# Moving the loads of the bottom ring from GpSimd's DMA queue to SyncE's, ahead of the loads of the top ring

**Trace summary.** The page is one execution under the profiler, slowest core; times in us unless marked ns, Lnnn a source line. Parts: engine busy times, 40 slices in busy tenths (PEclk is TensorE's granted clock), DMA queues, the critical chain, the costliest instruction groups (busy, mean ns, idle before and its releaser), DMA issues.

```text
span 6919.2 us, 151745 instructions
## 1 busy us (share of the span) xinstructions
PE 5293.0 (76%) x67376; PEld 2028.2 (29%) x67376; DVE 2661.3 (38%) x4802; ACT 1895.4 (27%) x2289; POOL 2531.2 (37%) x4106
## 2 busy tenths in 40 slices
PE   3885968859598695967959679596895958859695
PEld 1331323323233231322413223132331323323231
DVE  2244262433525335262342623426244252432525
ACT  0323222222232223322133221322223222222332
POOL 1515335152351524424244241533415334153341
PEclk8997979979799797988969889797897978979797
DMA  4725637365462744727356273562736536365351
GB/s 102 187 75 147 142 81 183 75 166 124 108 170 61 185 105 125 176 61 178 88 141 163 64 190 83 148 152 74 184 81 150 139 93 172 73 160 129 103 155 39
DMA packets 632061, 870.63 MB, mean 126 GB/s; under 512 B 137264, under 2 KB 516720, under 8 KB 631408
## 3 DMA queue, kind: packets, MB, share of 16 engines
q0 software_dynamic: 222720, 471.08, 27.3%
q1 hardware_dynamic: 408688, 389.83, 23.3%
HBM read 400.53 MB, written 134.78 MB: 77 GB/s over the span
## 4 chain that ended last, share of the span: by engine, by line
PE 59%; DVE 12%; DMA 11%; ACT 8%; SPq 6%; issue 4%; POOL 1%; ACTq 0%; DVEq 0%; POOLq 0%
PE psum L421 19%; PE psum L397 12%; PE psum L495 10%; PE psum L371 7%; SPq L271 5%; DMA near_b<-fb 5%; DVE xt L827 4%; DMA out_dram<-xt 4%; PE psum L505 3%; PE psum L497 3%; PE psum L382 3%; DVE ti L820 2%; ACT fb L565 2%; ACT xt L637 2%; ACT qt L573 2%
## 5 line engine op out<-in xcount | busy, mean ns | idle before, releaser
L305 POOL DMA_DIRECT2D rt<-normalised x2688 | 1509.0, 568 | 344.1 <-PE psum L371 293.1
L371 PE MATMUL psum<-rt,w 30*32 30x512 f32 x11264 | 1084.8, 644 | 714.6 <-ACT fb L565 500.8
L421 PE MATMUL psum<-near_t,w 128*32 128x512 f32 x5760 | 1512.7, 628 | 21.6 <-issue 16.9
L421 PE MATMUL psum<-near_b,w 128*32 128x512 f32 x5664 | 1515.9, 630 | 0.0
L397 PE MATMUL psum<-ft,wab 32*32 32x512 f32 x33792 | 1273.2, 621 | 76.6 <-ACT ft L554 73.2
L317 POOL DMA_DIRECT2D near_b<-fb x1056 | 578.5, 564 | 1826.2 <-PE psum L421 1258.6
L688 DVE TENSOR_TENSOR ti<-psum,qt 128x2048 f32<-128x2048 f32 (+1 forms) x176 | 386.2, 2194 | 1582.5 <-PE psum L397 1511.3
L691 DVE TENSOR_TENSOR ti<-psum,ti 128x2048 f32<-128x2048 f32 (+1 forms) x176 | 386.0, 2193 | 1198.2 <-PE psum L397 1198.2
L397 PEld LDWEIGHTS psum<-ft,wab 32*32 32x32 f32 x33792 | 531.7, 107 | 799.4 <-issue 490.5
L505 PE MATMUL psum<-xt,wls 128*128 128x512 f32 x1024 | 602.4, 705 | 190.9 <-ACT ti L631 187.5
L495 PE MATMUL psum<-xt,w0s 128*128 128x512 f32 x1536 | 711.7, 599 | 15.3 <-DMA hs<-xt 10.4
(11 more groups left out here) (127 smaller groups left out, 4387.6 us busy)
## 6 DMA issues: line engine op xcount, KB each, us to landing
rt<-normalised POOLq DMA_DIRECT2D x2688, 120.7 KB
near_b<-fb POOLq DMA_DIRECT2D x1056, 128.0 KB, 4.4
near_t<-ti SPq DMA_DIRECT2D x1040, 128.0 KB
normalised<-hs SPq DMA_DIRECT2D x64, 1032.0 KB, 5.1
xt<-x_dram SPq DMA_DIRECT2D x512, 128.0 KB
out_dram<-xt SPq DMA_DIRECT2D x128, 512.0 KB
hs<-xt SPq DMA_DIRECT2D x48, 256.0 KB, 6.9
rt<-xt SPq DMA_DIRECT2D x48, 256.0 KB, 6.1
```

The source lines that it names most:

```text
L305: pool.dma_start(rt[32 * g:32 * g + 30, 2 * (t % 2) + s % 2, half, 0:GROUPS * PAD - 2], bass.AP(src.tensor, src.offset, [[ROW_N, 10], [1, ...
L371: last = nc.tensor.matmul(psum[32 * g:32 * g + 32, a, 0:SIDE * n], w1[row:row + 30, kind, :], rt[row:row + 30, 2 * (t % 2):2 * (t % 2) + n ...
L421: last = nc.tensor.matmul(bank[rows:rows + 32, :], w2[:, kind, tap, :], ring[:, at:at + 2, dx:dx + SIDE], start=(k == 0), stop=(k == TAPS ...
```

**Timings so far.**

| what | value |
|---|---|
| time, median of 3 runs (lowest to highest) | 6916.21 us (6909.29 to 6941.83) |
| profiled execution: time, span | 6921.25 us, 6919.2 us |
| TensorE busy (matmul) | 5293.0 us, 76% |
| VectorE, ScalarE, GpSimd busy | 2661.3, 1895.4, 2531.2 us |
| granted TensorE clock, mean | 0.862 |
| chain of work that ended last: TensorE | 59% of the span |
| the same: DMA `near_b<-fb` | 5% |
| GpSimd's `near_b` issues: count, mean | 1056, 564 ns |
| `near_b<-fb`, issue to landing: min, median, max | 1.9, 4.4, 18.9 us |
| SyncE's `near_t` issues: count, median | 1040, 602 ns |
| SyncE's x load waiting for the output store | 173.5 us, 14 times |
| ScalarE's `fb` waiting for `near_b<-fb` | 627.5 us, 91 times |
| TensorE's L371 waiting for ScalarE's `fb` | 500.8 us, 156 times |
| VectorE's L688 (`ti`) waiting for `near_t<-ti` | 71.0 us, 11 times |

**Computes.**

```python
x = x + _L0_conv_ref(_gn(x), L0_conv_weight)        # 3x3 convolution, as FFT
# second layer, xs = _gn(x) with every channel an image of its own
f = mish(conv2d(xs, W1, b1))                        # 4 features
top, bot = (f[:, :, :H2], f[:, :, H2:])
ker = conv2d(jax.nn.relu(conv2d(bot, Wred, bred)), Wspan, bspan)
top_inv = (patches * ker[:, None]).sum(axis=2)      # patches: 3x3 of top
shuffled = concatenate([top_inv, roll(bot, -1, channels)], axis=rows)
out = mish(conv2d(shuffled, W2, b2))                # 64 -> 16 channels
x = x + xs * gate(out.mean(axis=(2, 3)))
x = x + _L2_conv_ref(_gn(x), ...)                   # channel mix, leaky, min-max scaling
x = x + _L3_conv_ref(_gn(x))                        # gated copy
```

**Change tried.**

`near_bottom` is deleted from GpSimd's program and put into SyncE's, with the same waits, sources and destinations. In SyncE's step d it stands after the four x loads and before `near_top(i, d - 1)`.

```diff
+            def near_bottom(i, d):
+                t = i * STEPS + d
+                sp.wait_ge(fb_made, 2 * t + 2)
+                for s in windows(d):
+                    for slot, pair in window_pairs(s):
+                        need(sp, c_summed, i * UNITS + ((pair - RING_B) // 4 + 1 if pair >= RING_B else 0))
+                        kept = {0: [RING_B], 1: [1, RING_B + 1]}.get(pair, [pair % RING_B])
+                        for at in kept:
+                            sp.dma_start(near_b[:, at, 1:SIDE + 1], fb[slot::4, :, s % 2, :]).then_inc(nb_loaded[t % 2], 16)
...
                 for d in range(STEPS + 1):
                     if n is not None and d == 0:
                         need(sp, out_stored, i * OUT_DMAS * 16)
                     if n is not None and d < PAIRS // 2:
                         load_x(n, 2 * d)
                         load_x(n, 2 * d + 1)
+                    if d < STEPS:
+                        near_bottom(i, d)
                     if d > 0:
                         near_top(i, d - 1)
...
                 for d in range(STEPS):
                     if d + 1 < STEPS:
                         load_r(i, d + 1)
-                    near_bottom(i, d)
```

More of the change, by code:

```diff
@@ L307, in load_r @@
                                            ).then_inc(r_loaded[t % 2], 16)
[L309 to L317, removed]
             def phase_a(i, n):
```

**Outcome.** New time over old: 1.1641, so slower.

| kernel | median (lowest to highest), us | ratio to before, 95% interval |
|---|---|---|
| before, runs of the same chip | 6912.75 (6881.77 to 6941.83) | |
| after | 8040.98 (8033.66 to 8069.91) | 1.1641 [1.1582, 1.1699] |

The account below looks back on a forecast made before the run. The prediction took the new order on SyncE's queue as what counts: 6916 us before, plus 170 for the head of phase A and 295 for the steady ring, about 7380 us, 8 times in 10 within 7180 to 7540.

Parts of the forecast that it names:

- GpSimd is freed and that brings nothing: On GpSimd's queue: without the near_b issues it is free sooner, but nothing waits for its rt loads; no gain.
- The landing of near_t: In the ring's steady state: near_t's six copies take an estimated 2 to 4 us to land after issue.
- The delay in an even step: Steady ring, after three waiting near_b issues: near_t lands about 2421, is read at 2416.96, so 4 to 5 us late.
- An odd step: Steady ring, after a single waiting near_b issue: near_t lands near 2401 to 2402, wanted at 2400.36, 1 to 2 us late.
- the steady steps: Ring of 16 images, four steps of each kind: about 365 us for late near_t, less 70 us, so 295 us.
- near_t behind the waits of near_b: SyncE's queue, steady ring: near_t, sent mid-step before, now stands behind near_b issues waiting for the step's last unit.
- The head of phase A: Start of phase A: near_b of step 0 now follows the output store and x loads; 12 us for each of 14 images, 170 us.

**Why the prediction was right in its direction and far off in its size.**

The forecast was 7380 us (7180 to 7540), 464 us slower than before. The kernel took 8041 us, 1128 us slower. The direction came from a mechanism that is there (near_t is sent late). Most of the size came from another, which the forecast left out.

**Main cause of the outcome.** The ring copies that end a step (near_t, from the tile `ti`, and near_b, from `fb`) now fly together with GpSimd's 16 rt loads, 1.9 MB, on DMA engines that are full. In the changed kernel six near_t copies landed 9 us after their last issue, at a DMA share of 0.99 and 223 GB/s, and TensorE stood for 11.36 us. With those loads held until the copies had landed, and the change otherwise as it is, six such copies landed in 1.7 us and the kernel took 7193.9 us (one run), 306 us over before on the same chip: some 820 of the 1128 us go with the collision. The same hold gave the kernel before only 52 us. The Trainium skill, page "DMA: Bandwidth & Descriptors", section "Issuing engines are not separate DMA queues", says that transfers started from SyncE, ScalarE or GpSimd end up on the same 16 DMA engines and interleave. The trace agrees: the loads of GpSimd's queue slow the copies of SyncE's, 9 us against 1.7. How the engines share out their packets between the queues isn't seen in these traces.

**GpSimd is freed and that brings nothing: this is the step that failed.** The prediction said that GpSimd, free of its near_b issues, reaches its rt loads sooner, that nothing waits for them, and that this brings nothing. Hardly anything does wait for them (TensorE once, 34.1 us), but what they do to others was put at nothing, and it was the largest term, some 820 us. In the kernel before, GpSimd issued them behind the last bottom pair (2412.77 for 1.62 us, then 16 loads from 2414.35), and near_t had been issued in mid-step, from 2407.98 to 2411.78: near_t was ahead of the bulk. The change broke both. In one such step of the changed kernel, the rt loads no longer wait for the end of the step (2790.69, ahead of the first waiting bottom pair at 2792.32), and near_t goes out behind that.

**The landing of near_t, put at 2 to 4 us: the mis-sized term.** It measured 9 us after the last issue, about 8 in the median. The delay in an even step (two units of `conv2`) was put at 4 to 5 us; TensorE's gap in one of them was 11.36 us, and in the chain that ended last, over one image, the idle pieces of such steps are 8.51, 8.36, 8.32 and 3.34 us. An odd step (one unit) was put at 1 to 2 us; its pieces there are 8.85, 3.80, 5.46, 0.84 and 2.13 us. Without the collision the sum comes close: the steady steps had been summed to 295 us, and with the loads held the kernel took 306 us more than before on the same chip. That is partly luck. The copies landed in 1.7 us, less than the 2 to 4 assumed, VectorE still waited 1705 us for near_t, a wait that the sum named and gave no price, and the hold itself was worth 52 us in the kernel before.

**near_t behind the waits of near_b.** That mechanism is real. VectorE's wait for near_t went from 71 to 2411 us, and with the copies on their old queues and only near_t made to wait for the end of the step, the kernel took 7621 us, 732 over before. But in the changed kernel it acts mainly by putting near_t among the rt loads. With only the order on SyncE's queue undone (top pairs first) the kernel still lost 1093 us, because then the bottom pairs are last and meet the same loads (8.7 us to land, share 1.08). Undone with the loads held, the order was worth some 210 us (306 against 92 over before).

**The head of phase A, put at 12 us for each of 14 images, 170 us in all.** This term was too large. In the changed kernel the head is some 3.3 us longer in each of the 14, and with only the bottom pairs of step 0 moved the whole kernel took 6901.84 us, ratio 1.0019 [0.9996, 1.0041], 13 us over before. The prediction kept the end of the output store where it was. Before, the x loads began 40.2 to 43.7 us after the first store issue; after, 33.1 to 34.8 us. The kernel in which only those bottom pairs were moved has 31.8 to 34.7 us, so it is their leaving that brings the x loads forward. Eight copies and the store had been in each other's way (near_b took until 2301.9 from an issue at 2279.5), and now the copies follow the store and land 2.4 us after their last issue.

**The clock.** The sum had no term for it. Behind a gap of 11.36 us the granted clock is 0.50 (1.2 GHz), and the first 24 matmul records take 5.12 us, the next 24 2.71 us. In the steady ring of one image TensorE was busy 10.7 us longer for the same 3553 matmuls, at a clock of 0.85 in place of 0.95; in the whole kernel it was 152 us. The Trainium skill, page "TensorE: Matmul & The Clock Gate", section "What's actually happening", gives 1.2 GHz as the rate of an idle or cold engine. The trace agrees with its 0.50 behind the gap.

**What the order and the queue still cost.** With the top pairs first and the loads held the kernel takes 7003 us, against 6858 for the kernel before with the same hold: 145 us for having the bottom pairs on SyncE's queue. There fb waits 1117.7 us for near_b, against 548.1. A slower landing on that queue isn't the reason: the copies land there 1.7 us after their last issue in the median, against 3.7 us from GpSimd's queue. What the traces do show is that all six bottom copies stand behind near_t and are issued at the end of the step, for 4.0 us in one step, where GpSimd has one or three left. That this makes the 145 us is likely, and no run shows it alone.

**What stays open.** The rt loads' collision has two sides, their earlier start (some 3 us against the last bottom pair) and near_t's later one. With near_t alone made late and the rt loads starting where they did, the loss was 732 us; the 396 us to the full loss mix the earlier start with the rest of the move. A near_b copy goes in 144 packets on SyncE's queue and in 48 on GpSimd's. With the loads held that does no visible harm, but whether more packets make a copy slower among the rt loads wasn't tested.

**What to carry to other kernels.**

A queue whose engine waits before each issue does more than order its own transfers: it also holds back the bulk behind them. Before moving a transfer to another queue, ask what stood behind it and what will now be in flight beside it, above all next to the copies that end a step. Take a landing time only from copies that met the same company; where the DMA share of the stretch is near 1, the bytes in flight divided by the rate give an estimate (here 1.9 MB of rt loads and 0.8 MB of near_t at 223 GB/s are 12 us, and from the first near_t issue to the landing it was 13). And if critical small copies and bulk prefetches must share the engines, try holding the prefetch until the copies have landed: here that wait was worth some 820 us in the changed kernel and 0.8% in the kernel before.

**What the runs showed of the hardware.**

- Six copies of 128 KB from SBUF to SBUF, issued in about 4 us on SyncE's queue, landed 1.7 us after the last issue with the rt loads held back, and 9 us after it with 1.9 MB of rt loads in flight. Four x loads followed them in both. In the full stretches shown the rate was 223, 230 and 233 GB/s in three kernels.
- With the rt loads held, the bottom copies landed 1.7 us after their last issue from SyncE's queue and 3.7 us from GpSimd's (medians). Each copy made 144 packets on the first and 48 on the second.
- Taking the bottom copies of step 0 out of the way of the output store brought the start of the following x loads some 9 us forward.
